# Second attention: one pair of GpSimd operations scales the statistics of incoming and outgoing rows, and rows are gathered four iterations ahead in place of five

### Which function is being tuned?

```python
x = x + xattn0(layernorm(x), ctx)
x = x + ffn0(layernorm(x))          # 32 experts, 4 for each row
x = x + xattn1(layernorm(x), ctx)   # rotary positions
x = x + ffn1(layernorm(x))          # 8 experts, 2 for each row

def layernorm(x, eps=1e-5):
    m, v = mean(x, -1), var(x, -1)
    return (x - m) / sqrt(v + eps)
```

### Which lines change?

In the second attention, VectorE no longer finishes each set of statistics at once. It takes the raw statistics of incoming and outgoing rows one after the other, and at the end of the body aggregates both into one buffer and writes the negated means and the shifted variances of both in two operations. GpSimd scales both with one power and one product of up to four columns, where there were two of each with two columns. The sum of gathered rows moves from iteration n+4 to n+3, so that it stands in the same body as the statistics of its rows, and the gathers move from n+5 to n+4. What ScalarE needs for normalising n+2 in body n comes from the statistics that end VectorE's body n-1. The first attention keeps its order.

```diff
 def body_with_gathers(i, on):
-    if on(5):
-        gather(i.at(5), 0)
-    if on(-2):
-        scale_outputs(i.at(-2))
-    if on(5):
-        gather(i.at(5), 1)
-    if on(3):
-        scale_inputs(i.at(3))
+    if on(4):
+        gather(i.at(4), 0)
+    if (on(-2) or on(2)) and i.n > -2:
+        scale_both(i.at(-1), slice(0 if on(-2) else 2, 4 if on(2) else 2))
+    if on(4):
+        gather(i.at(4), 1)
+    if i.n == -3:
+        scale_both(i, slice(2, 4))
...
+def scale_both(i, cols):
+    q = 1 - i.par
+    pool.wait_ge(s["offsets"], i.n + 4)
+    nc.gpsimd.tensor_tensor(small["rs"][q][:, cols], small["ve"][q][:, cols], power[:, cols], ALU.pow
+                            ).then_inc(s["rstd_both"], 1)
+    pool.wait_ge(s["rstd_both"], i.n + 4)
+    nc.gpsimd.tensor_tensor(small["mm"][q][:, cols], small["rs"][q][:, cols], small["nm"][q][:, cols],
+                            ALU.mult).then_inc(s["scaled_both"], 1)
...
+def moments_of_both(i, out_on, in_on):
+    q = i.par
+    if out_on:
+        dve.wait_ge(s["stats_r"], i.at(-1).g * 2 + 2)
+    if in_on:
+        dve.wait_ge(s["stats_a"], i.at(3).g * 2 + 2)
+    dve.nop(nofuse=True)
+    mv = small["mv"][1 - q]
+    for at, st, has in ((0, "st_r", out_on), (4, "st_a", in_on)):
+        for j in range(2):
+            if has:
+                last = nc.vector.bn_aggr(mv[:, at + 2 * j:at + 2 * j + 2],
+                                         small[st][1 - q][:, 6 * j:6 * j + 6])
+    last.then_inc(s["moments_both"], 1)
+    hold(dve, s["moments_both"], i.n + 4)
+    cols = slice(0 if out_on else 2, 4 if in_on else 2)
+    moments = mv.rearrange("p (i c) -> p i c", c=2)
+    nc.vector.tensor_scalar(small["nm"][1 - q][:, cols], moments[:, cols, 0], -1.0, None, ALU.mult)
+    nc.vector.tensor_scalar(small["ve"][1 - q][:, cols], moments[:, cols, 1], EPS, None, ALU.add
+                            ).then_inc(s["offsets"], 1)
...
 # VectorE, body_with_sums
 if on(-3):
     read_logits(p3)
 if on(3):
-    hold(dve, s["combined"], i.at(3).n + 1)
-    stats(i.at(3), small["st_a"], small["mv_a"], "stats_a", "moments_a")
-if on(4):
-    combine(i.at(4))
+    combine(i.at(3))
 if on(-1):
     add_output(pv)
+if on(3):
+    hold(dve, s["combined"], i.at(3).n + 1)
+    tile_stats(i.at(3), small["st_a"], "stats_a")
 if on(-3):
     choose(p3)
 if on(-1):
-    output_stats(pv)
+    hold(dve, s["added"], pv.g + 1)
+    tile_stats(pv, small["st_r"], "stats_r")
+if on(3) or on(-1):
+    moments_of_both(i, on(-1), on(3))
...
 # ScalarE
 def normalise(i):
-    act.wait_ge(s["mean_a"], i.g + 1)
+    act.wait_ge(s["scaled_both"], i.n + 1)      # second attention
...
 def expert_rows(i):
-    act.wait_ge(s["rstd_r"], i.g + 1)
+    act.wait_ge(s["scaled_both"], i.n + 5)      # second attention
```

More of the change, by code:

```diff
@@ L307, in build @@
                  "mx_here", "t_psum", "probs", "o_psum", "o_recip", "o_normed", "wo_psum",
-                 "added", "stats_r", "moments_r", "pool_r", "rstd_r", "mean_r", "neg_r", "neg_a", "rows_added", "t_ready", "tt_psum", "tt",
+                 "added", "stats_r", "moments_r", "pool_r", "rstd_r", "mean_r", "moments_both", "offsets", "rstd_both", "scaled_both", "rows_added", "t_ready", "tt_psum", "tt",
                  "gate_psum", "logits", "top8", "chosen", "top_kept", "row_sum", "combined", "mask_here", "mean_a")
@@ L329, in attention @@
             lg, tp, ta = carve2(2 * (E1 if layer else E0)), carve2(16), carve2(16, U32)
-            small = {n: carve2(w) for n, w in (("st_a", 12), ("mv_a", 4), ("ve_a", 2), ("rs_a", 2), ("mm_a", 2), ("st_r", 12),
-                                               ("mv_r", 4), ("ve_r", 4), ("rs_r", 4), ("nm", 2), ("nm_a", 2), ("mm", 4),
-                                               ("rs1", 2))}
+            small = {n: carve2(w) for n, w in (
+                (("st_a", 12), ("st_r", 12), ("mv", 8), ("nm", 4), ("ve", 4), ("rs", 4), ("mm", 4)) if layer else
+                (("st_a", 12), ("mv_a", 4), ("ve_a", 2), ("rs_a", 2), ("mm_a", 2), ("st_r", 12), ("mv_r", 4), ("ve_r", 4),
+                 ("rs_r", 4), ("nm", 2), ("mm", 4), ("rs1", 2)))}
             gb = carve2(2 * K0 * D) if layer else None
@@ L425, in scale_inputs @@
                         ve, rs = small["ve_a"][i.par], small["rs_a"][i.par]
[L426 to L429, removed]
+                        hold(pool, s["moments_a"], i.g + 1)
+                        nc.gpsimd.tensor_scalar(ve, small["mv_a"][i.par].rearrange("p (i c) -> p i c", i=2)[:, :, 1],
+                                                EPS, None, ALU.add).then_inc(s["eps_a"], 1)
                         pool.wait_ge(s["eps_a"], i.g + 1)
                         nc.gpsimd.tensor_tensor(rs, ve, power[:, 0:2], ALU.pow).then_inc(s["rstd_a"], 1)
[L432 to L437, removed]
+                    def scale_both(i, cols):
[6 more added lines that the diff above has]
+                                                ALU.mult).then_inc(s["scaled_both"], 1)
                     def spread(i, dst, src, done):
@@ L452, in scale_outputs @@
                         mean, var = moments[:, :, 0], moments[:, :, 1]
[L453 to L458, removed]
@@ L459, in scale_outputs @@
-                        pool.wait_ge(s["pool_r"], i.g + 1)
[L460 to L467, removed]
@@ L468, in scale_outputs @@
-                        if not layer:
-                            last = nc.gpsimd.tensor_scalar(small["rs1"][q], rs[:, 0:2], 1.0, None, ALU.add)
-                        last.then_inc(s["rstd_r"], 1)
+                        hold(pool, s["moments_r"], i.g + 1)
+                        nc.gpsimd.tensor_scalar(ve[:, 2:4], var, 1.0 + EPS, EPS * EPS, ALU.mult, ALU.add)
+                        nc.gpsimd.tensor_scalar(ve[:, 0:2], var, EPS, None, ALU.add).then_inc(s["pool_r"], 1)
+                        nc.gpsimd.tensor_scalar(nm, mean, -1.0, None, ALU.mult).then_inc(s["mean_r"], 1)
@@ new lines, in scale_outputs @@
+                        pool.wait_ge(s["pool_r"], i.g + 1)
+                        nc.gpsimd.tensor_tensor(rs, ve, power[:], ALU.pow).then_inc(s["mean_r"], 1)
+                        pool.wait_ge(s["mean_r"], i.n * 2 + 2)
+                        nc.gpsimd.tensor_tensor(
+                            small["mm"][q].rearrange("p (c i) -> p c i", i=2),
+                            rs.rearrange("p (c i) -> p c i", i=2),
+                            nm.unsqueeze(1).broadcast_to([P, 2, 2]), ALU.mult)
@@ L472, in keep_top @@
+                        nc.gpsimd.tensor_scalar(small["rs1"][q], rs[:, 0:2], 1.0, None, ALU.add).then_inc(s["rstd_r"], 1)
                     def keep_top(i):
@@ L505, in body_with_gathers @@
                     def body_with_gathers(i, on):
-                        if on(5):
-                            gather(i.at(5), 0)
-                        if on(-2):
-                            scale_outputs(i.at(-2))
-                        if on(5):
-                            gather(i.at(5), 1)
-                        if on(3):
-                            scale_inputs(i.at(3))
-                        if on(5):
-                            gather(i.at(5), 2)
+                        if on(4):
[6 more added lines that the diff above has]
+                            scale_both(i, slice(2, 4))
+                        if on(4):
+                            gather(i.at(4), 2)
                         if on(-4):
                             keep_top(i.at(-4))
-                        if on(5):
-                            gather(i.at(5), 3)
+                        if on(4):
+                            gather(i.at(4), 3)
                     if layer:
-                        for n in range(-5, ITERS + 4):
+                        for n in range(-4, ITERS + 4):
                             body_with_gathers(Step(0, n, base), lambda k: 0 <= n + k < ITERS)
@@ L539, in stats, with tile_stats @@
                         last.then_inc(s[moments_sem], 1)
[L540 to L548, removed]
+                    def tile_stats(i, st, done):
+                        for j in range(2):
+                            nc.vector.bn_stats(st[i.par][:, 6 * j:6 * j + 6],
+                                               X[:, bass.ds(i.n * 2 + j, 1), :].rearrange("p i d -> p (i d)")
+                                               ).then_inc(s[done], 1)
@@ L743, in expert_rows @@
                         q = i.par
-                        act.wait_ge(s["rstd_r"], i.g + 1)
+                        if layer:
+                            act.wait_ge(s["scaled_both"], i.n + 5)
+                        else:
+                            act.wait_ge(s["rstd_r"], i.n + 1)
                         if not i.first(2):
@@ L749, in expert_rows @@
                         act.nop(nofuse=True)
-                        mm, rs = small["mm"][q], small["rs_r"][q]
+                        mm, rs = small["mm"][q], small["rs" if layer else "rs_r"][q]
                         c = 0 if layer else 2
@@ L772, in normalise @@
```

(8 more changed lines are left out.)

### What did one profiled run look like?

One profiled execution on the slowest core, in us unless ns is written; L12 is line 12 of the kernel. 1 busy time (PEld: TensorE's weight loads), 2 busy tenths in 40 slices (PEclk: granted clock), 3 DMA queues, 4 the chain that ended last, 5 costly groups with the idle time before them and its releaser, 6 DMA issues. The chain is left out here.

```text
span 1772.5 us, 57156 instructions
## 1 busy us (share of the span) xinstructions
PE 1363.7 (77%) x20302; PEld 1062.3 (60%) x20303; DVE 1182.0 (67%) x3485; ACT 957.2 (54%) x2354; POOL 1126.2 (64%) x1456
## 2 busy tenths in 40 slices
PE   5999999649687777776177777777863799999874
PEld 3677777414477776676155555555642577877663
DVE  5788888689577777776268888887869222222265
ACT  3677777536354554553067676666745344444432
POOL 4777777400577777774677777777410677777773
PEclk9999999869799999998579999999985799999988
DMA  5211111000144444446242222222100112212274
GB/s 174 78 38 44 36 44 37 21 7 1 46 107 107 108 107 103 108 108 74 61 155 64 62 57 61 56 60 57 38 17 1 44 54 53 55 54 53 56 208 154
DMA packets 136996, 122.87 MB, mean 69 GB/s; under 512 B 27675, under 2 KB 121915, under 8 KB 136123
## 3 DMA queue, kind: packets, MB, share of 16 engines
q0 software_dynamic: 26624, 56.35, 14.0%
q1 hardware_dynamic: 110078, 64.47, 12.0%
q10 hardware_dynamic: 192, 0.67, 0.1%
HBM read 80.24 MB, written 41.18 MB: 69 GB/s over the span
## 5 line engine op out<-in xcount | busy, mean ns | idle before, releaser
L1473 POOL DMA_INDIRECT arena<-expert_rows,token_of_slot x432 | 416.9, 965 | 281.9 <-issue 219.4
L418 POOL DMA_INDIRECT arena<-slot_results,slot x256 | 250.2, 978 | 113.2 <-issue 84.0
L1864 DVE TENSOR_TENSOR arena<-bank,arena 128x352 f32<-128x352 f32 x144 | 75.5, 525 | 222.4 <-ACT arena L1843 222.3
L1797 PE MATMUL bank<-W,arena 128*128 x576 | 196.9, 466 | 0.9 <-ACT arena L1855 0.9
L1708 POOL DMA_INDIRECT token_results<-arena,slot x144 | 141.2, 981 | 53.3 <-issue 41.7
L707 ACT ACTIVATE arena<-bank 128x512 f32<-128x512 f32 x256 | 132.2, 603 | 79.3 <-PE bank L882 79.3
L578 DVE TENSOR_REDUCE mx<-bank 128x8 f32<-128x512 f32 x256 | 158.5, 682 | 11.1 <-PE bank L845 7.8
L1571 PE MATMUL bank<-arena 128*128 128x128 f32 x1152 | 151.8, 289 | 0.0
L441 POOL TENSOR_TENSOR arena<-arena,fixed 128x1024 f32<-128x1024 f32 x64 | 121.3, 1916 | 45.2 <-ACT arena L725 45.2
L1571 PEld LDWEIGHTS bank<-arena 128*128 128x128 f32 x1152 | 145.1, 205 | 0.2
L1811 PEld LDWEIGHTS bank<-W,arena 128*128 128x128 f32 (+1 forms) x864 | 115.1, 192 | 37.8 <-issue 30.5
(11 more groups left out here) (212 smaller groups left out, 3374.2 us busy)
## 6 DMA issues: line engine op xcount, KB each, us to landing
slot_results<-arena SPq DMA_DIRECT2D x72, 256.0 KB
arena<-in_ctx SPq DMA_DIRECT2D x64, 128.0 KB
expert_rows<-arena SPq DMA_DIRECT2D x64, 128.0 KB, 1.9
arena<-token_results SPq DMA_DIRECT2D x32, 256.0 KB, 4.1
arena<-expert_rows,token_of_slot POOLq DMA_INDIRECT x432, 2.6
W<-in_w SPq DMA_DIRECT2D x4, 1032.0 KB, 5.2
X<-in_x SPq DMA_DIRECT2D x32, 128.0 KB, 2.2
arena<-slot_results,slot POOLq DMA_INDIRECT x256
```

Of the source, the lines that this page charges most:

```text
L418: nc.gpsimd.indirect_dma_start(out=gb[i.par][:, to:to + D], out_offset=None, in_=ys, in_offset=bass.IndirectOffsetOnAxis(ap=slot[:, at, k: ...
L1473: nc.gpsimd.indirect_dma_start(out=XE[n % R][:, c * ROW:(c + 1) * ROW], out_offset=None, in_=ts, in_offset=bass.IndirectOffsetOnAxis(ap=to ...
L1797: last = nc.tensor.matmul(H_[2 * r + u][:, 0:F1], XT[i.par][:, c * P:(c + 1) * P], W1a[:, bass.ds(x_e, 1), u * F1:(u + 1) * F1], start=Tru ...
```

### What were the times without the change?

| what | before |
|---|---|
| median of three runs | 1774.57 us |
| profiled execution, time beside its span | 1774.29 us, 1772.5 us |
| VectorE busy, 1000 to 1100 us (second attention) | 85.35 us |
| GpSimd busy, 1000 to 1100 us | 77.11 us |
| TensorE busy, 1000 to 1100 us | 77.15 us |
| ScalarE busy, 1000 to 1100 us | 69.66 us |
| granted TensorE clock, 1000 to 1100 us | 1.00 of full speed |
| first gather issued, first normalisation starts | 850.20 us, 876.06 us |
| last gather issued | 1258.99 us |

### What was expected?

The prediction took VectorE's order of work as the first limit, with GpSimd close behind; 14 us from some 27 iterations and about 3 us from the earlier start made 17 us less, 1757 us, between 1738 and 1772.

### Faster or slower?

New time over old: 0.9901, so faster.

The changed kernel takes 1757.88 us (median; 1755.46 to 1758.16) where the kernel before takes 1775.24 us: a ratio of 0.9901 with a 95% interval of 0.9887 to 0.9916, or 17.4 us less.

What follows compares the result with a forecast made beforehand.

Steps and rivals of the forecast that it cites:

- VectorE as the first limit, and GpSimd close behind: Second attention, steady part: VectorE's order of work sets the 13.26 us iteration, GpSimd is a second limit close behind.
- VectorE saves 0.45 us an iteration: VectorE's body, second attention: one pair of small operations less (about 0.25 us) and two pauses of about 0.1 us.
- GpSimd's turn falls by 1.2 us, to 12.0 us: GpSimd, second attention: one power and product less an iteration; 1.54 us, of which 0.30 us would pass anyhow.
- VectorE sets about 12.7 us: Second attention, steady part: after losing 0.45 us, VectorE's work still sets the iteration, at about 12.7 us.
- 27 x 0.5: Second attention: some 27 iterations, each 0.5 us shorter, put at 14 us of gain.
- The earlier start gives about 3 us: Start of the second attention: one gather body less before the first normalisation gives about 3 us more.
- The strongest way to the other side: Normalising n+2: a gather (1.25 us) delays ScalarE, 0.5 us net in 27 iterations, 1788 us; slower had chance 0.14.
- GpSimd as the true limit, 1742 us: Second attention: if GpSimd truly sets the pace, the gain is 27 x 1.2 = 32 us; no chance of its own.

### Why was the prediction right?

The prediction was 1757 us, with a range of 1738 to 1772 us; 1757.88 us were measured. The main cause of the 17.4 us is that the change shortened two limits that stood within a few tenths of a microsecond of each other, VectorE's order of work (from 12.9 to 13.1 us an iteration to 12.44) and GpSimd's turn (from 13.1 to 13.4 us to 12.5 to 12.6), so that the steady iteration of the second attention went from 13.26 to 12.58 us: 0.68 us in each of about 24 steady iterations, or 16 us.

That both halves were needed is shown by undoing one at a time. With VectorE finishing the two sets of statistics apart again, the kernel took 1766.56 us, 8.2 us under the kernel before, and GpSimd waited for VectorE. With GpSimd scaling in two pairs again it took 1764.47 us, 8.5 us under, and GpSimd waited for nobody.

The second of these isn't the old GpSimd, though. Its turn was 12.77 us with two pairs, mainly because the gather behind a product started after a pause of 0.16 us in place of 0.48 us. So about 0.4 us of GpSimd's relief came without merging the pairs, and one pair less gave only the last 0.2 us. VectorE's merged statistics beside GpSimd's old turn of 13.1 to 13.4 us weren't run; by that turn they would have gained little in the second half of the loop (an estimate). The move of sums and gathers by one iteration wasn't undone alone either.

Point by point:

- VectorE as the first limit, and GpSimd close behind: right that they stood close together, wrong in the order. With one of eight gathers left out, and nothing else, the kernel before ran at 13.09 us an iteration: VectorE's pace. With all eight, GpSimd's turn in that kernel, without any wait, took 13.1 to 13.4 us (its powers of incoming rows start at 1080.25, 1093.38, 1106.52 and 1119.94 us). So in the second half of the loop GpSimd led by a little. VectorE then waited about 0.4 us for gathered rows in some iterations.
- VectorE saves 0.45 us an iteration: right in kind, about right or low in size. With one gather left out on both sides VectorE's pace fell from 13.09 to 12.44 us, by 0.65 us. In stretches with all eight where VectorE led, it fell from 12.93 us (1010.07 to 1074.70 us before) to 12.45 us (965.15 to 1014.96 us after), by 0.48 us.
- GpSimd's turn falls by 1.2 us, to 12.0 us: this term was mis-sized. Up to 1014 us it was about that: the changed kernel's powers came 12.2 and 12.6 us apart with 0.6 and 0.9 us of waiting in it, so some 11.7 us of work. From 1027 us on the turn takes 12.5 to 12.6 us (from one power at 1121.23 to the next at 1133.85 us) and holds no wait but the usual pauses. What grew is the stretch from the first small copy of the expert choice to the next gather. It was 0.5 us before (1084.07 to 1084.57), with copies of 0.20 us each; it is 1.27 us after (1115.02 to 1116.29), with copies of 0.43 and 0.73 us beside two sums of VectorE, and the gather behind them takes 0.2 us longer. The last section shows when this began. The four-column power, too, takes 1.05 us where one of two columns took 0.75 to 1.0.
- So VectorE sets about 12.7 us: 12.58 us were measured over the steady part. Part of this match is luck. VectorE's own pace came out lower, at 12.44 us, and GpSimd, which wasn't to count any more, set 12.55 us in most iterations. The working is loose besides: 13.26 less 0.45 is 12.81, and 27 x 0.5 is 13.5, not 14.
- The earlier start gives about 3 us: the second set of maxima comes 2.5 us earlier, but 1.2 us of that were there when the stage's first gather was issued, so that the start gave about 1.3 us. The steady iterations gave more than was forecast, 16 us for 14, so that the two errors cancel.
- The strongest way to the other side, a gather that stands in GpSimd's way and makes ScalarE late: it exists, but is small. With one gather less the changed kernel took 1751.39 us, and ScalarE's wait for GpSimd fell from 10.5 to 0.4 us. The whole of GpSimd's remaining hold is about 0.1 us an iteration in the steady part; the prediction put 0.5 us net on it.
- GpSimd as the true limit, 1742 us: refuted as the only limit. Relieved of one gather (1.25 us) and nothing else, the kernel before gained 7.3 us and not 32 us. With GpSimd's pair merged and VectorE's statistics apart the pace was 12.99 us, and GpSimd waited about 1.1 us an iteration.

Single long iterations add to the gain in the profiled executions and weren't tested apart. In the kernel before the granted clock is 0.66 of full speed between 1161 and 1166 us, and 0.67 between 1228.8 and 1234 us, so part of these stretches ran at the lower of its two levels (1.2 in place of 2.4 GHz). From one set of maxima to the next, the iterations around them take 14.13 and 14.54 us, about a microsecond longer than the others. TensorE had waited 1.98 and 1.90 us for the maxima ahead of them, but also 1.91, 2.00 and 1.93 us at 1095, 1108 and 1135 us, and the clock stayed at 1.00 there. In the changed kernel the clock was 1.00 from 1000 to 1250 us, with waits of 0.66 to 0.96 us for the maxima. Whether the shorter wait is the reason stays open. So does how often such stretches come in executions without a profile.

### What carries over to other kernels?

When two engines are both full and neither waits long for the other, take both turns apart by the timeline before sizing a change: relieving one gives only the distance to the other. Leaving out a piece of one engine's work, here one gather of eight, brings out the other engine's pace; check it against a stretch of the whole kernel in which that engine leads. And size the operations that stay on an engine at their new place in time, not only those that go: beside other work they may take longer than before.

### What did the runs show of the hardware?

GpSimd's small copies depend on what VectorE does beside them. In the changed kernel the second one starts together with VectorE's sum of two SBUF inputs at 1115.41 us and ends at 1116.14 us, just behind it (1116.09). With one gather less it falls beside other work. The rows for this copy, 1000 to 1200 us (shortest, median and longest ns), first of the changed kernel:

```profile
L474 POOL COPY top_at<-arena x16: 191/727/729, 1001.1 to 1190.6; 128x16 uint32<-128x16 uint32 x16
```

Then of the changed kernel with one gather less:

```profile
L476 POOL COPY top_at<-arena x17: 192/198/205, 1000.0 to 1199.3; 128x16 uint32<-128x16 uint32 x17
```

The same copy takes 727 or 198 ns. The Trainium skill (GPSIMD Engine Reference, Architecture) says that GpSimd's SBUF read and write ports are shared with VectorE; the 727 ns beside a VectorE sum agree with that. No run moved this copy alone, but it moves within the changed kernel. Timeline, 1013 to 1029 us, GpSimd:

```profile
1013.71 0.19 POOL L474 COPY top_at<-arena 128x16 uint32<-128x16 uint32 x1
...
1020.13 0.94 POOL L419 DMA_INDIRECT arena<-slot_results,slot  x1 [2.43 <-issue]
...
1027.72 0.73 POOL L474 COPY top_at<-arena 128x16 uint32<-128x16 uint32 x1
```

Up to 1014 us the copy takes 0.19 to 0.20 us and GpSimd has time to wait for VectorE. A pause of 2.43 us ahead of a gather then makes GpSimd late, the copy falls beside the sum that starts at 1027.71 us, and it takes 0.73 us in each iteration up to 1242 us. That is how GpSimd's turn grew by almost a microsecond in the middle of the loop.

The second surprise was the pause of 0.48 us between a product and the next gather in the kernel before, and of 0.15 to 0.16 us in all kernels with the new order of waits, also where GpSimd worked in two pairs with the same sizes. With two pairs an iteration that is 0.64 us of GpSimd's turn. The change took one further wait out ahead of each product, and a no-op ahead of one of the two; which of these makes the pause wasn't tried.

The third is a pause of GpSimd that the profile puts to no releaser. It comes twice in each of the four kernels with eight gathers, ahead of the 114th and the 226th gather of the stage. In the kernel before:

```profile
1021.69 0.96 POOL L418 DMA_INDIRECT arena<-slot_results,slot  x1 [2.14 <-issue]
...
1209.19 1.19 POOL L418 DMA_INDIRECT arena<-slot_results,slot  x1 [1.74 <-issue]
```

In the changed kernel the first is the one of 2.43 us above. The second, timeline, 1193 to 1210 us:

```profile
1197.28 0.94 POOL L419 DMA_INDIRECT arena<-slot_results,slot  x1 [2.08 <-issue]
...
1199.75 0.88 ACT L804 ACTIVATE arena<-X,arena 128x128 f32 x2 [2.08 <-POOL arena L440]
...
1201.04 1.12 PE L910 MATMUL bank<-arena,fixed 32*64 32x256 f32 x32 [1.49 <-ACT arena L830]
...
1203.27 0.88 DVE L644 SCALAR_TENSOR_TENSOR arena<-bank,fixed 128x256 f32<-128x256 f32 x2 [2.44 <-PE bank L956]
```

GpSimd starts a gather 2.08 us late instead of 0.30 us, ScalarE then TensorE wait in turn, and VectorE's wait for TensorE becomes 2.44 us in place of about 1.05 us; that iteration takes 13.84 us. This is the way in which a late GpSimd costs time here. What such a pause costs depends on the slack: the pause of 2.43 us hardly lengthened its own iteration (12.75 us), since GpSimd was still waiting for VectorE then. With VectorE's statistics apart, where GpSimd waits in each iteration, the second pause (2.08 us) cost nothing: that iteration took 13.11 us. With GpSimd in two pairs again both cost about 2 us (iterations of 14.52 and 15.46 us in place of 12.77). What makes the pause stays open.
